# One in-order stream of chunks in place of three layer stages and the expert gate, all eight chunks through the first feed-forward net and then all eight through the second

**Trace summary.** How to read it: one execution, slowest core, us unless ns; L and a number is a source line. 1 busy time by engine, 2 the same in 40 slices (tenths; PEclk the granted TensorE clock), 3 DMA queues, 4 the chain that set the end, 5 groups by cost and what they waited for, 6 DMA issues and landing times.

```text
span 1791.8 us, 33272 instructions
## 1 busy us (share of the span) xinstructions
PE 1428.6 (80%) x9906; PEld 1079.1 (60%) x9906; DVE 1076.3 (60%) x2869; ACT 833.6 (47%) x1425; POOL 471.1 (26%) x723
## 2 busy tenths in 40 slices
PE   4989699434998167999999999999999984329991
PEld 3767577333998134666666666666666553319991
DVE  6667766550222645777777778878777775422224
ACT  2432144112554133666666666666666652105550
POOL 1001000374555032221211222222211001745551
PEclk9999899556999568999999999999999996559996
DMA  8400000014775321111110001111110000136774
GB/s 296 175 0 1 0 1 0 20 52 132 224 227 170 115 68 45 45 46 44 44 44 31 28 29 44 44 44 44 44 44 15 16 1 8 52 104 204 228 224 146
DMA packets 94836, 138.72 MB, mean 77 GB/s; under 512 B 13955, under 2 KB 71819, under 8 KB 92706
## 3 DMA queue, kind: packets, MB, share of 16 engines
q1 hardware_dynamic: 84050, 120.32, 21.5%
q0 software_dynamic: 9088, 16.88, 2.7%
q10 hardware_dynamic: 1616, 0.53, 0.1%
HBM read 88.71 MB, written 50.79 MB: 78 GB/s over the span
## 4 chain that ended last, share of the span: by engine, by line
PE 46%; DVE 5%; ACT 4%; DMA 4%; issue 4%; POOL 3%; SPq 1%; ACTq 0%; POOLq 0%; DVEq 0%
PE banks L1117 11%; PE banks L1102 11%; PE banks L1077 11%; PE banks L571 4%; PE banks L581 4%; POOL sorted L504 3%; ACT work L1212 3%; PE banks L1124 2%; PE banks L1083 2%; DVE x L805 2%; DMA shared<-mixed 1%; DVE m_rec L1338 1%; PE banks L1142 1%; DVE m_own L1338 1%; ACT q_rec L1207 1%
## 5 line engine op out<-in xcount | busy, mean ns | idle before, releaser
L1212 ACT ACTIVATE work<-banks 128x1024 f32<-128x1024 f32 x384 | 377.7, 1024 | 100.2 <-PE banks L1102 99.3
L1338 DVE TENSOR_REDUCE m_rec<-banks 128x2 fp32r<-128x512 f32 x512 | 335.1, 684 | 74.3 <-PE banks L1077 73.5
L613 ACT ACTIVATE work<-banks,work 128x256 f32<-128x256 f32 x312 | 147.9, 474 | 218.9 <-PE banks L571 218.8
L1307 POOL TENSOR_SCALAR parts<-shared,headmask 96x256 fp32r<-96x256 f32 x256 | 117.5, 475 | 462.3 <-PE banks L1083 317.1
L1077 PE MATMUL banks<-wide,q_rec 96*128 96x512 f32 x512 | 228.7, 455 | 5.2 <-DVE m_rec L1338 4.7
L1338 DVE TENSOR_REDUCE m_own<-banks 128x2 fp32r<-128x512 f32 x256 | 170.0, 686 | 49.8 <-PE banks L1077 49.4
L511 POOL DMA_INDIRECT mixed<-shared,row_index x156 | 153.3, 983 | 168.0 <-DVE shared L780 138.8
L581 PEld LDWEIGHTS banks<-work 128*128 128x128 f32 x1248 | 187.6, 191 | 15.7
L504 POOL DMA_INDIRECT sorted<-work,slot x128 | 123.7, 967 | 247.6 <-DVE slot L682 208.9
L581 PE MATMUL banks<-work 128*128 128x128 f32 x1248 | 188.7, 275 | 0.0
L571 PE MATMUL banks<-xn,work 128*128 128x256 f32 x624 | 188.6, 387 | 0.0
(11 more groups left out here) (224 smaller groups left out, 2202.3 us busy)
## 6 DMA issues: line engine op xcount, KB each, us to landing
work<-in_experts SPq DMA_DIRECT2D x78, 578.0 KB, 3.9
sorted<-shared SPq DMA_DIRECT2D x16, 1032.0 KB, 16.0
xb<-sorted SPq DMA_DIRECT2D x78, 129.0 KB
shared<-mixed SPq DMA_DIRECT2D x16, 512.0 KB, 4.0
shared<-draft_k SPq DMA_DIRECT2D x48, 128.0 KB, 2.6
shared<-draft_q SPq DMA_DIRECT2D x48, 128.0 KB, 2.6
shared<-draft_rq SPq DMA_DIRECT2D x48, 128.0 KB, 2.6
draft_k<-splits SPq DMA_DIRECT2D x16, 256.0 KB, 2.0
```

Source lines behind the costliest of these rows:

```text
L613: nc.scalar.activation(b.h[:, n % 2, m, :], bank[:, m, 0:SLOTS], ACT.Gelu, bias=b.wb[:, n % DEPTH, 1024 + m:1025 + m]).then_inc(s["z_gelu" ...
L1212: nc.scalar.activation(b.p[:, k.slot("unit", P_SLOTS), :].rearrange("p (a n) -> p a n", a=2), bank[:, st:st + 2, :], ACT.Exp, scale=SCALE) ...
L1307: ins = nc.gpsimd.tensor_scalar(b.k_own[0:QK, 4 * g + h, :], b.k_parts[:, g, 0:SEQ], b.headmask[0:QK, h:h + 1], 1.0, ALU.mult, ALU.mult)
L1338: nc.vector.reduce_max(cols[:, t, at:at + 2 * step:step], src.rearrange("p (a n) -> p a n", a=2), AX.X).then_inc(s["s_free"], 1)
```

**Timings so far.**

| what | value |
|---|---|
| time, median of three runs | 1794.96 us (1794.51 to 1797.02) |
| the profiled execution's own time | 1793.59 us |
| its span in the profile | 1791.8 us |
| PE busy | 1428.6 us (80%) |
| DVE busy | 1076.3 us (60%) |
| ACT busy | 833.6 us (47%) |
| POOL busy | 471.1 us (26%) |

**Reference program.**

```python
x = x + 0.5 * ffn(layernorm(x))            # 1: feed-forward net, 128 -> 512 -> 512 -> 128, weights +1/-1
x = x + linear_attention(layernorm(x))     # 2: per sequence of 256 tokens, 32 heads
x = x + 0.5 * ffn(layernorm(x))            # 3: the same net with the same weights
x = x + 0.5 * experts(layernorm(x))        # 4: 8 experts, each token goes to its 2 best
x = x + attention(layernorm(x))            # 5
x = x + 0.5 * experts(layernorm(x))        # 6: the same experts
...
def linear_attention(x):
    q, k, v = relu(x @ Wqkv.T)             # heads of 4 features
    v = concat([v, 1]); vk = sum_n(v * k); r = vk @ q
    return (r[:D] / (r[D:] + 1e-15)) @ Wproj.T + bias
...
def experts(x):
    topw, sel = top_k(x @ Wr + br, 2)      # the gate
    return sum over the two of softmax(topw) * (gelu(x @ W1[e] + b1[e]) @ W2[e] + b2[e])
```

**Change tried.** The functions of the first feed-forward stage, the attention stage, the second feed-forward stage and the first gate are replaced by one list of events, `FRONT`, which every engine walks in the same order. There are 16 passes: passes 0 to 7 take chunks 0 to 7 through the first net, and passes 8 to 15 take them through the second. Beside pass n stand the attention steps of chunk n-2 and n-3, and later the gate steps of the chunk whose second net was pass n-2 (the last three come earlier or at the end). The eight matmul banks are shared anew: four for the net, one for its input, one for its output and the turned output, one for results that ScalarE reads, one for those that VectorE reads.

The layer statistics are no longer taken for all tiles at once but for each chunk and layer by 13 small GpSimd instructions, with a power of -0.5 in place of the square root. GpSimd also takes over the normalisation of the chunks, the doubling of rows for the gate, and it scatters a chunk's rows during the passes. The weights of the net's middle layer are now made on ScalarE rather than GpSimd. The second gate (layer 6) keeps its old form with `gate=True`. Removed function bodies are left out of this diff, since they stand above.

```diff
+A_AT = tuple(range(NCH))
+B_AT = tuple(range(NCH, 2 * NCH))
+PASSES = 2 * NCH
+CHUNK_OF = [A_AT.index(n) if n in A_AT else B_AT.index(n) for n in range(PASSES)]
+FRONT_SEMS = ["stat", "xn_ready", "xt_full", "x_hi", "x_split", "z_full", "z_hi", "z_split", "y_full", "y_copied",
+              "yt_full", "y_added", "l_xn", "biased", "act_full", "act_free", "dve_full", "dve_free", "den", "inv"]
+FFN_XT, FFN_Y, ACT_BANK, DVE_BANK = 4, 5, 6, 7
+ACT_EVENTS = ("l_turn", "l_kv", "l_q", "g_turn")
+DVE_EVENTS = ("l_sum", "l_num", "l_proj", "g_lg", "g_rank")
+STATS_OPS = 13
+def front_order():
+    beside = {}
+    for c, a in enumerate(A_AT):
+        for step, slot, what, e in ((2, 0, "l_turn", 0), (2, 1, "l_kv", 0), (2, 2, "l_kv", 1), (2, 3, "l_q", 0),
+                                    (2, 4, "l_sum", 0), (3, 0, "l_num", 0), (3, 2, "l_num", 1), (3, 4, "l_proj", 0)):
+            beside.setdefault((a + step, slot), []).append((what, c, e))
+    for c, at in enumerate(B_AT):
+        late = {14: ((1, 2), (1, 3), (1, 4)), 15: ((1, 5), (1, 5), (1, 5)), 13: ((2, 0), (2, 1), (2, 2))}
+        for (step, slot), what in zip(late.get(at, ((2, 0), (2, 2), (2, 4))), ("g_turn", "g_lg", "g_rank")):
+            beside.setdefault((at + step, slot), []).append((what, c, 0))
+    def side(n, slot):
+        for what, c, e in beside.get((n, slot), []):
+            yield what, c, e
+            if what == "l_proj":
+                yield "bn", c, 2
+                yield "stat", c, 2
+            if what == "g_rank":
+                yield "scatter", c, 0
+    def ready(n):
+        if n < PASSES:
+            if n in A_AT:
+                yield "bn", CHUNK_OF[n], 0
+                yield "stat", CHUNK_OF[n], 0
+            yield "xn", n, 0
+    def turn_y(n):
+        yield "turn_y", n, 0
+        layer = 1 if n in A_AT else 3
+        yield "bn", CHUNK_OF[n], layer
+        yield "stat", CHUNK_OF[n], layer
+        yield ("l_xn" if layer == 1 else "g_rows"), CHUNK_OF[n], 0
+    yield from ready(0)
+    yield "turn_x", 0, 0
+    yield from ready(1)
+    yield "first", 0, 0
+    for n in range(PASSES):
+        if n > 0:
+            yield "last", n - 1, 0
+        yield "mid", n, 0
+        if n > 0:
+            yield from turn_y(n - 1)
+        yield from side(n, 0)
+        yield "mid", n, 1
+        yield from side(n, 1)
+        yield "mid", n, 2
+        yield from side(n, 2)
+        if n + 1 < PASSES:
+            yield "turn_x", n + 1, 0
+            yield from ready(n + 2)
+        yield "mid", n, 3
+        yield from side(n, 3)
+        if n + 1 < PASSES:
+            yield "first", n + 1, 0
+        yield from side(n, 4)
+    yield "last", PASSES - 1, 0
+    yield from turn_y(PASSES - 1)
+    yield from side(PASSES, 5)
+FRONT = list(front_order())
+ACT_TURN = {event: n for n, event in enumerate(ev for ev in FRONT if ev[0] in ACT_EVENTS)}
+DVE_TURN = {event: n for n, event in enumerate(ev for ev in FRONT if ev[0] in DVE_EVENTS)}
+BN_TURN = {event[1:]: n for n, event in enumerate(ev for ev in FRONT if ev[0] == "bn")}
+STAT_TURN = {event[1:]: n for n, event in enumerate(ev for ev in FRONT if ev[0] == "stat")}
+def front_tensor(pe, nc, b, s, m):
+    bank = b.banks
+    for what, c, e in FRONT:
+        if what in ACT_EVENTS:
+            turn = ACT_TURN[what, c, e]
+            if turn > 0:
+                pe.wait_ge(s["act_free"], turn)
+            out = bank[:, ACT_BANK, :]
+        if what in DVE_EVENTS:
+            turn = DVE_TURN[what, c, e]
+            if turn > 0:
+                pe.wait_ge(s["dve_free"], turn)
+            out = bank[:, DVE_BANK, :]
...
+        elif what == "last":
+            if c > 0:
+                pe.wait_ge(s["y_added"], c)
+            for k in range(HB):
+                pe.wait_ge(s["z_split"], 8 * c + 5 + k)
+                pe.matmul(bank[:, FFN_Y, :], b.k2[:, k, :], b.g_hi[:, k, :], start=k == 0, stop=False)
+                mm = pe.matmul(bank[:, FFN_Y, :], b.k2[:, k, :], b.g_lo[:, k, :], start=False, stop=k == HB - 1)
+            mm.then_inc(s["y_full"], 1)
+        elif what == "turn_y":
+            pe.wait_ge(s["y_copied"], c + 1)
+            for j in range(CT):
+                mm = pe.transpose(bank[:, FFN_Y, P * j:P * j + P], b.y[:, P * j:P * j + P], b.ident[:, :])
+            mm.then_inc(s["yt_full"], 1)
...
+        elif what == "g_turn":
+            pe.wait_ge(m["xn_ready"], c + 1)
+            for j in range(CT):
+                mm = pe.transpose(out[:, P * j:P * j + P], b.xrow2[:, c % 2, j, 0, 0:C], b.ident[:, :])
+            mm.then_inc(s["act_full"], 1)
...
+def front_gpsimd(pool, nc, b, s, m):
+    def stat(c, layer):
+        n = STATS_OPS * STAT_TURN[c, layer]
+        done = s["stat"]
+        tiles = slice(CT * c, CT * c + CT)
+        mean, diff, var, spare, r, t = (b.ln[:, k, tiles] for k in range(6))
+        even, odd = b.bn[:, tiles, 0:3], b.bn[:, tiles, 3:6]
+        pool.wait_ge(b.bn_done, CT * (BN_TURN[c, layer] + 1))
+        nc.gpsimd.tensor_tensor(mean, even[:, :, 1], odd[:, :, 1], ALU.add).then_inc(done, 1)
+        nc.gpsimd.tensor_tensor(diff, even[:, :, 1], odd[:, :, 1], ALU.subtract).then_inc(done, 1)
+        nc.gpsimd.tensor_tensor(var, even[:, :, 2], odd[:, :, 2], ALU.add).then_inc(done, 1)
+        pool.wait_ge(done, n + 3)
+        nc.gpsimd.tensor_scalar(mean, mean, 0.5, None, ALU.mult).then_inc(done, 1)
+        nc.gpsimd.tensor_tensor(diff, diff, diff, ALU.mult).then_inc(done, 1)
+        nc.gpsimd.tensor_scalar(var, var, 1.0 / C, LN_EPS, ALU.mult, ALU.add).then_inc(done, 1)
+        pool.wait_ge(done, n + 6)
+        nc.gpsimd.tensor_scalar(diff, diff, 0.25, None, ALU.mult).then_inc(done, 1)
+        pool.wait_ge(done, n + 7)
+        nc.gpsimd.tensor_tensor(var, var, diff, ALU.add).then_inc(done, 1)
+        pool.wait_ge(done, n + 8)
+        nc.gpsimd.tensor_tensor(r, var, b.half_power[:, 0:CT], ALU.pow).then_inc(done, 1)
+        pool.wait_ge(done, n + 9)
+        nc.gpsimd.tensor_tensor(t, r, r, ALU.mult).then_inc(done, 1)
+        pool.wait_ge(done, n + 10)
+        nc.gpsimd.tensor_tensor(t, t, var, ALU.mult).then_inc(done, 1)
+        pool.wait_ge(done, n + 11)
+        nc.gpsimd.tensor_scalar(t, t, -0.5, 1.5, ALU.mult, ALU.add).then_inc(done, 1)
+        pool.wait_ge(done, n + 12)
+        nc.gpsimd.tensor_tensor(r, r, t, ALU.mult).then_inc(done, 1)
+        pool.wait_ge(done, n + 13)
+    def normalised(out, t):
+        return nc.gpsimd.tensor_scalar(out, b.x[:, t, :], b.ln[:, 0, t:t + 1], b.ln[:, 4, t:t + 1],
+                                       ALU.subtract, ALU.mult)
+    for what, c, e in FRONT:
+        if what == "stat":
+            stat(c, e)
+        elif what == "xn":
+            if c > 0:
+                pool.wait_ge(s["xt_full"], c)
+            for j in range(CT):
+                ins = normalised(b.xn[:, j, :], CT * CHUNK_OF[c] + j)
+            ins.then_inc(s["xn_ready"], 1)
...
+        elif what == "l_xn":
+            if c > 0:
+                pool.wait_ge(s["act_full"], ACT_TURN["l_turn", c - 1, 0] + 1)
+            for j in range(CT):
+                ins = normalised(b.l_xn[:, j, :], CT * c + j)
+            ins.then_inc(s["l_xn"], 1)
+            if c == 0:
+                pool.wait_ge(b.loaded["lin"], 16 * b.n_loads["lin"])
+            pool.wait_ge(s["l_xn"], c + 1)
+            xs = b.x[:, CT * c:CT * c + CT, :]
+            nc.gpsimd.tensor_tensor(xs, xs, b.pb0[:, None, :].to_broadcast([P, CT, C]), ALU.add).then_inc(s["biased"], 1)
+        elif what == "g_rows":
+            if c == 0:
+                pool.wait_ge(b.loaded["moe"], 16 * b.n_loads["moe"])
+                pool.wait_ge(b.cleared, 16 * CLEARS)
+            if c > 1:
+                pool.wait_ge(m[f"rows_{(c - 2) % RING}"], 128 * ((c - 2) // RING + 1))
+                pool.wait_ge(s["act_full"], ACT_TURN["g_turn", c - 2, 0] + 1)
+            for j in range(CT):
+                t = CT * c + j
+                nc.gpsimd.tensor_scalar(b.xrow2[:, c % 2, j, :, 0:C], b.x[:, t:t + 1, :].to_broadcast([P, 2, C]),
+                                        b.ln[:, 0, t:t + 1], b.ln[:, 4, t:t + 1], ALU.subtract, ALU.mult)
+            nc.gpsimd.tensor_copy(b.xrow2[:, c % 2, :, :, C].bitcast(U32), b.own_rows[:, CT * c:CT * c + CT, :]
+                                  ).then_inc(m["xn_ready"], 1)
+        elif what == "scatter":
+            pool.wait_ge(m["slot"], c + 1)
+            pool.wait_ge(m["xn_ready"], c + 1)
+            for j in range(CT):
+                for k in range(2):
+                    nc.gpsimd.indirect_dma_start(
+                        b.sorted[:, :], bass.IndirectOffsetOnAxis(ap=b.slot[:, CT * c + j, k:k + 1], axis=0),
+                        b.xrow2[:, c % 2, j, k, :], None).then_inc(m[f"rows_{c % RING}"], 16)
...
+def front_vector(v, nc, b, s, m):
+    bank = b.banks
+    nc.vector.memset(b.before[:, 0, :], 0.0).then_inc(m["counted"], 1)
...
+        if what == "bn":
+            if e == 0:
```

(205 more changed lines are left out.)

313 lines of the change are left out of this document (124 added, 189 removed).

**Outcome.** Change in run time: -1.1%.

The changed kernel takes 1775.8 us (median of four runs, 1773.8 to 1779.9) against 1795.35 us before (the median of four runs too); the ratio is 0.9893 with a 95% interval of 0.9874 to 0.9912. It is 19.5 us faster, where 55 us had been forecast, and lies just above the range of 1712 to 1775 us.

A forecast was written before the change was run, and what follows sets the result against it. TensorE was to bound the attention passes (20 us), GpSimd the gate passes (17.5 us) and a 59 us tail. Scatters done at 359 us instead of 417, the rest unchanged, gave about 55 us less: 1740 us, range 1712 to 1775.

The forecast's parts named there:

- the direction: Whole kernel: predicted faster, about 55 us less, with chances of 0.87 faster, 0.03 same and 0.10 slower.
- TensorE's share: Passes of the stream: TensorE sets the attention passes at 20 us each, above GpSimd's 16 us.
- the sum: TensorE's work for sixteen nets, eight attentions and eight gates: 195 + 62 + 16 = 273 us, 20 us an attention pass.
- the 213 that had been forecast: First part of the stream: passes 0 to 9 were to end near 213 us.
- the price of the statistics: GpSimd's statistics chain: estimated at 4 us, where VectorE's whole chain takes 2.6 us.
- the price of the normalisations: GpSimd in the stream: a normalisation at the bias add's 1.27 us, the doubled rows at 2.5 us.
- A gate pass: GpSimd in the stream: one statistic, doubled rows, a normalisation and 10 us of scatters, 17.5 us, above TensorE's 14.
- Passes 10 to 14: Gate part of the stream: GpSimd sets the pace and these passes end near 300 us.
- The tail behind them: GpSimd after pass 14: three chunks' scatters, two statistics and the last gate in line, 59 us.
- the forecast end of the scatters: First gate: scatters done at 359 us instead of 417, all behind it unchanged, about 55 us less.
- the old end of the scatters: First gate of the kernel before: 64 scatters from about 340 us were read as ending near 417 us.
- The way to the other side that was named: GpSimd's small dependent instructions with the power cost 8 us a chunk: attention passes 28 us, time near 1820 us; slower: 0.10.

**Why the prediction was wrong about the size.**

**The cause of the measured outcome.** The change is 19.5 us faster because nets and linear attention now run in one stream, which starts sooner and has no gap between the layers. With nets and attention alone in one stream, and the first gate as it was before, the second net ended 24.6 us sooner (292.3 instead of 316.9 us) and the kernel took 1775.6 us, as the change does with 1775.8. Of the 24.6 us, 5.0 were gained before the first attention step, and 19.6 at the two changes of stage, where 24.7 and 27.1 us had passed between one layer's last chunk and the next layer's first. An attention chunk itself became no cheaper: it took 8.2 us in its own stage and adds 8.9 us to a pass of the stream. That split is read from the two traces; no run has the one part without the other. Putting the gate into the stream as well gained nothing: GpSimd, which there has statistics, normalisation and scatters in one line, became the busiest engine of the gate passes and finished the scatters at 401.3 us, against 397.0 us with the gate behind.

**Right: the direction, and TensorE's share.** TensorE was forecast to set the attention passes at 20 us each. They took 21.1 us, and the steady ones took the same 21.1 us when 12 us of GpSimd's statistics were left out of each. Of this, 1.55 us a pass is a wait of TensorE until VectorE has read the attention's last result out of the bank that they share (9.3 us in six passes), which the sum had not had. The net of pass 9 was through at 219.0 us, 6 us after the 213 that had been forecast. It was a near thing: with the measured prices GpSimd had 20.4 us of work in an attention pass, not 16, and pass 2 took 21.0 us in the change but 16.6 with either part of that work made cheaper.

**Right: the price of the statistics.** They were estimated at 4 us on GpSimd, from 2.6 us on VectorE, and took 4.26 us a chunk, of which the power is 1.04 us.

**Wrong: the price of the normalisations.** The step that failed was to give GpSimd's normalisation of 512 columns the price of its bias add, 1.27 us, and to the doubled rows twice that, 2.5 us. They took 3.14 and 4.85 us. The bias add is one instruction of 512 columns, a normalisation four of 128, each with two operations and two scalars read per partition. Single instructions showed 0.78 us for such a one and 0.37 us for an add of the same 128 columns. No other row would have warned either. In the kernel before, VectorE did the same instruction:

```profile
L87 DVE TENSOR_SCALAR xn<-x,ln 128x128 f32 x68 | 18.8, 343 | 0.0
```

GpSimd takes 2.3 times that (794 ns), but by VectorE's row four of them are 1.37 us, hardly more than the 1.27 that was assumed. GpSimd's own multiply and add with two scalars, in the preparation of the weights, took 2.47 us for 2048 columns, from which I estimate 0.6 us for 512. It writes another type and has other operations; which of these makes the normalisation dear was not tried, so the price is measured and its reason stays open. The Trainium skill, GPSIMD Engine Reference, section 4.1 (Engine selection), has GpSimd about twice as slow as VectorE for two inputs and roughly at line rate for one input; the trace does not agree with the second part for these f32 instructions, and the measurement decides: with one tensor as input, a multiply by one scalar took 0.58 us for 128 columns, more than the 0.37 us of the add of two tensors, and the normalisation 2.3 times VectorE's time.

**What that cost.** A gate pass on GpSimd was 22.5 us (10.1 scatters, 4.3 statistics, 5.0 rows, 3.1 input) where 17.5 had been forecast. (The forecast's own terms add up to 17.8.) Passes 10 to 14 took 106 us instead of 87.5: passes 12 to 14 took 21.6 to 23.1 us each at GpSimd's pace, pass 11 took 15.5, and pass 10 took 23.3 us before any scatter, with 4.3 us in which TensorE waited for VectorE. The tail behind them took 76 us instead of 59. Three chunks' scatters and two statistics had been counted. There were four chunks' scatters (40 us), three steps of statistics and rows (26 us) and 10.6 us of waiting, most of it for the last chunk's gate. With the 6 us of passes 0 to 9 this is the 42 us between the forecast end of the scatters, 359 us, and the measured 401.3.

The test of it: with the normalisations replaced by plain adds, so that their price was near the assumed one, a gate pass took 17.5 us, the scatters ended at 371.9 us and the kernel took 1748.1 us. So the normalisations are about 29 of the 42 us (a little less against the assumed price, since the adds were cheaper than it), and the other 13 lie in pass 10, the miscounted tail and the attention passes. That the time then came within 8 us of the forecast of 1740 is partly luck: the forecast had taken 417 us for the old end of the scatters, which was 421.7, and this hid 4.7 of the 13 us.

**The way to the other side that was named** (small dependent instructions with the power at 8 us a chunk) did not come about. The risk sat beside it, in the wider instructions that had looked cheap.

**Left open.** With the gate behind the stream the experts started 4.0 us sooner than in the change, and yet the two times are equal. The layer-5 attention, which neither touches, was that much longer in the one traced execution of each (854.4 and 850.5 us); over the six traced kernels it lay between 848.3 and 854.4 us, and no run here shows why. Nor was it tried what makes the stream start 5.0 us sooner.

**What to carry to other kernels.**

When work moves to an engine that was nearly idle, do not price an instruction from its neighbours. Here the new engine's add, the old engine's row of the very same instruction, and the new engine's scaling with two scalars all gave 1.4 us or less for a chunk's normalisation, and it took 3.14. Where no row has the same operations, operands and types on the new engine, run one such instruction at the end of a kernel, as was done here after the fact; it costs a few microseconds. Then add up the new engine's line for one pass and for the tail, chunk by chunk: here GpSimd went from nearly idle to the busiest engine of the gate passes, and with the scatters and the rows in its line the gate in the stream was worth no more than the gate behind it.

Ask also what an overlap removes. Before the change TensorE was busy 28.25 of 30 us in the middle of the attention stage, so there was little of it left to fill; what the stream took away were the gaps at the changes of stage.
